# A graph layer on one core: messages of a group made ahead of adding the last group's sums, with two banks of sums and two one-hot buffers

**Profiler page.** The page is one execution under the profiler, slowest core; times in us unless marked ns, Lnnn a source line. Parts: engine busy times, 40 slices in busy tenths (PEclk is TensorE's granted clock), DMA queues, the critical chain, the costliest instruction groups (busy, mean ns, idle before and its releaser), DMA issues.

```text
span 796.2 us, 12778 instructions
## 1 busy us (share of the span) xinstructions
PE 634.0 (80%) x3279; PEld 516.3 (65%) x3280; DVE 526.6 (66%) x1295; ACT 184.8 (23%) x651; POOL 453.1 (57%) x511
## 2 busy tenths in 40 slices
PE   3885777677787677889788789786658999999995
PEld 2652565565676566557566566655547899999994
DVE  8714565565556575565756675656649991999994
ACT  2533111111111211111112112202223523332331
POOL 4217777777677777667767677676702260343314
PEclk9997678888868988787969788868868999999998
DMA  7258455545455555445545445553400002001000
GB/s 224 85 126 248 124 135 135 136 135 135 123 135 133 134 135 134 103 116 135 132 111 138 115 124 134 120 132 102 108 1 1 1 2 84 28 27 34 30 19 29
DMA packets 61659, 81.61 MB, mean 103 GB/s; under 512 B 30893, under 2 KB 42299, under 8 KB 61469
## 3 DMA queue, kind: packets, MB, share of 16 engines
q0 software_dynamic: 18816, 52.21, 24.6%
q1 hardware_dynamic: 41597, 27.41, 12.7%
q10 hardware_dynamic: 1184, 1.18, 0.5%
HBM read 74.11 MB, written 6.64 MB: 101 GB/s over the span
## 4 chain that ended last, share of the span: by engine, by line
DVE 26%; PE 23%; POOL 22%; issue 19%; DMA 4%; DVEq 2%; ACT 1%; ACTq 1%; POOLq 0%; SPq 0%
POOL G L392 22%; PE ps L500 9%; DVE xnT L1161 5%; DVE xnT L1164 5%; DMA G<-htab,srcr 4%; PE ps L624 3%; PE ps L611 2%; PE ps L572 2%; PE ps L435 2%; DVE msg L950 1%; DVE stats L805 1%; DVE G L1106 1%; DVE x L1110 1%; PE ps L448 1%; PE ps L570 1%
## 5 line engine op out<-in xcount | busy, mean ns | idle before, releaser
L392 POOL DMA_INDIRECT G<-htab,srcr x392 | 374.6, 956 | 154.2 <-issue 129.8
L500 PE MATMUL ps<-msg,oh 128*128 128x260 f32 x784 | 249.2, 487 | 70.2 <-DVE oh L964 70.2
L500 PEld LDWEIGHTS ps<-msg,oh 128*128 128x128 f32 x784 | 191.7, 251 | 122.2 <-issue 80.3
L950 DVE TENSOR_TENSOR msg<-G,ps 128x1024 f32<-128x1024 f32 x98 | 119.1, 1215 | 9.6 <-ACT ps L728 4.5
L611 PEld LDWEIGHTS ps<-xnT,w 128*128 128x128 f32 x800 | 95.1, 195 | 3.9 <-issue 1.8
L611 PE MATMUL ps<-xnT,w 128*128 128x128 f32 x800 | 95.6, 279 | 2.1 <-ACT wide L786 1.6
L624 PE MATMUL ps<-w,wide 128*128 128x256 f32 x400 | 90.7, 380 | 2.4 <-DVE acc L1130 2.4
L624 PEld LDWEIGHTS ps<-w,wide 128*128 128x128 f32 x400 | 74.0, 190 | 12.2 <-issue 3.2
L410 POOL TENSOR_SCALAR G<-acc,mw 128x256 f32<-128x256 f32 x23 | 21.2, 923 | 94.0 <-DVE mw L1169 34.4
L727 ACT ACTIVATE msg<-et,negR 128x32 f32<-128x32 f32 x49 | 15.7, 321 | 228.2 <-DVE rj L945 220.1
L964 DVE TENSOR_TENSOR oh<-ps,dmod 128x512 f32<-128x512 f32 x96 | 65.7, 684 | 0.0
(11 more groups left out here) (154 smaller groups left out, 706.1 us busy)
## 6 DMA issues: line engine op xcount, KB each, us to landing
dstb<-dstu_d SPq DMA_DIRECT2D x49, 256.0 KB
G<-htab,srcr POOLq DMA_INDIRECT x392
htab<-hst SPq DMA_DIRECT2D x25, 130.0 KB, 2.3
out<-G SPq DMA_DIRECT2D x24, 128.0 KB, 1.7
w<-in_L_ffn_w SPq DMA_DIRECT2D x4, 512.0 KB
kT<-w_d SPq DMA_DIRECT2D x1, 1600.0 KB, 6.4
x<-in_x SPq DMA_DIRECT2D x2, 640.0 KB, 9.5
srcr<-in_src SPq DMA_DIRECT2D x48, 4.0 KB
```

What stands on the lines that cost most here:

```text
L392: gp.indirect_dma_start(G[:, q % RING, k, :], None, htab, bass.IndirectOffsetOnAxis(ap=srcr[:, q, k:k + 1], axis=0)).then_inc(s_g[q % RING ...
L500: m = pe.matmul(ps[:, 3, 0:ROW], oh[:, k, :], msg[:, k, :], start=(k == 0), stop=(k == TILES - 1))
L950: dve.tensor_tensor(msg[:, tiles, 0:HF].rearrange("p k (h o) -> p k h o", h=HEADS), G[:, q % RING, tiles, 0:HF].rearrange("p k (h o) -> p ...
```

**Old kernel.**

| what | before |
|---|---|
| median of three runs | 794.91 us |
| the profiled execution's own time | 797.97 us |
| span of its profile | 796.2 us |
| TensorE busy (x3279) | 634.0 us, 80% |
| VectorE busy (x1295) | 526.6 us, 66% |
| GpSimd busy (x511) | 453.1 us, 57% |
| ScalarE busy (x651) | 184.8 us, 23% |
| gathers L392, x392 | 374.6 us busy, 956 ns each |
| first gather starts, last gather ends | 58.23 us, 576.00 us |
| sums L500, x784 recorded | 249.2 us busy, 487 ns each |
| granted TensorE clock, 200 to 500 us | 0.81 |
| granted TensorE clock, 580 to 796 us | 0.95 |

**Task.**

```python
h = jnp.einsum('ni,hio->hno', x, W)                     # x is the layer-normed input
e = attn_src[:, src_idx] + attn_dst[:, dst_idx]
e = jnp.where(e >= 0, e, 0.2 * e) * edge_weight[None, :]
e_exp = jnp.exp(e - jnp.max(e))
denom = jax.ops.segment_sum(e_exp.T, dst_idx, num_segments=num_nodes).T
alpha = e_exp / (denom[:, dst_idx] + 1e-10)
msg = h[:, src_idx] * alpha[..., None]
out = jax.vmap(lambda m: jax.ops.segment_sum(m, dst_idx, num_segments=num_nodes))(msg)
```

**Modification.** The sums of even and odd groups go to two PSUM banks, and the logits' partial products of both share bank 0. The one-hot matrix gets two buffers; that of the next group is made before the next group's logits, always for the modulo form; a group that visits whole blocks makes its own anew and counts them with onehot_block. VectorE makes both halves of the messages at once at the start of a step, then adds the sums of the group before. ScalarE takes the exponentials before it splits the sums of the group before. TensorE waits for the sums of two groups before, not of the last one. The loads of the edge lists wait for the running maximum instead of the one-hot matrix.

```diff
--- before.py
+++ after.py
@@ -146,7 +146,7 @@
         gsc = free[:, 0:BODY * D].rearrange("p (j n) -> p j n", j=BODY)
         ob = free[:, (BODY + 2) * D:(BODY + 6) * D].rearrange("p (j n) -> p j n", j=4)
         msg = sb("msg", [P, TILES, ROW])
-        oh = sb("oh", [P, TILES, P])
+        oh = sb("oh", [P, 2, TILES, P])
         ohT = sb("ohT", [P, 2, GE], BF16)
         et = sb("et", [P, TILES * HEADS])
         rm = sb("rm", [P, 1])
@@ -204,6 +204,12 @@
 
 
 
+        def logits_of(p):
+            return ps[:, 0, p * P:p * P + WP * TILES]
+
+        def sums_of(p):
+            return ps[:, 3 - 2 * p, 0:ROW]
+
         exq = ps[:, 7, 256:256 + 4 * TILES].rearrange("p (k h) -> p k h", k=TILES)
         iotap = ps[:, 7, 384:512]
         FIRST_BATCHES = ((0, 1), (1, BODY - 1))
@@ -291,11 +297,11 @@
                     sp.wait_ge(S["rows_staged"], t + 1)
                     sp.dma_start(htab[t * P:(t + 1) * P, :], hst[:, t % BODY, :]).then_inc(s_tab[t % BODY], 16)
 
-                m, row = registers(sp, 1, 0)
+                m, row = registers(sp, 2, 0)
 
                 def step(g, q, side=None):
                     if g is None or g >= LISTS:
-                        sp.wait_ge(S["onehot_last"], m)
+                        sp.wait_ge(S["running_max"], m)
                         sp.sem_inc(S["sp_go"], 1)
                         sp.reg_add(m, m, 1)
                     r = sp.snap(row, min_val=0, max_val=NG - 2) if g is None else g
@@ -363,7 +369,7 @@
             gp.memset(ctxT[:, :], 0.0).then_inc(S["constants_ready"], 1)
 
             for name, c in dict(pair_taken=1, mix_added=1, added_last=1, summed_last=1, max_kept_last=1, columns_block=1, attn_dst_block=1,
-                                onehot_block=1, summed_block=1, added_block=1, factor_block=1, max_kept_block=1, added_first=1,
+                                summed_block=1, added_block=1, factor_block=1, max_kept_block=1, added_first=1,
                                 factor_first=1, max_kept_first=1, sums_split=2).items():
                 gp.sem_inc(S[name], c)
 
@@ -466,21 +472,21 @@
             pe.wait_ge(S["attn_dst_split"], 1)
             pe.wait_ge(S["xnT_ready"], NB)
 
-            cursor, expanded, visited = registers(pe, 0, 1, 1)
+            cursor, expanded, visited, marked = registers(pe, 0, 1, 1, 0)
             regs = [registers(pe, 0, 0, 0) for _ in range(LISTS)]
 
             def add_dst(p, b, columns):
 
                 for k in range(TILES):
 
-                    m = pe.matmul(ps[:, p, WP * k:WP * (k + 1)], ohT[:, columns, k:GE:TILES], ad3[:, bass.ds(b, 1), :, :].rearrange("p a j h -> p (a j h)"),
+                    m = pe.matmul(ps[:, 0, p * P + WP * k:p * P + WP * (k + 1)], ohT[:, columns, k:GE:TILES], ad3[:, bass.ds(b, 1), :, :].rearrange("p a j h -> p (a j h)"),
                                   start=False, stop=False, skip_group_check=True)
                 return m
 
             def expand(g):
 
                 first, _, last = blocks_of(pe, regs, g % LISTS)
-                pe.matmul(ps[:, g % 2, 0:WP * TILES], zrow[:, 0:P], zrow[:, 0:WP * TILES], start=True, stop=False, skip_group_check=True)
+                pe.matmul(logits_of(g % 2), zrow[:, 0:P], zrow[:, 0:WP * TILES], start=True, stop=False, skip_group_check=True)
                 with pe.If(first < last):
                     with pe.Fori(first, last) as b:
                         pe.reg_add(expanded, expanded, 1)
@@ -495,28 +501,34 @@
 
                 pe.matmul(ps[:, 2, 0:P], rm[:, 0:1].to_broadcast([P, P]), ident[:, :], start=True, stop=True).then_inc(S["max_turned"], 1)
 
-            def add_messages(tiles):
+            def add_messages(p, tiles):
                 for k in tiles:
-                    m = pe.matmul(ps[:, 3, 0:ROW], oh[:, k, :], msg[:, k, :], start=(k == 0), stop=(k == TILES - 1))
+                    m = pe.matmul(sums_of(p), oh[:, p, k, :], msg[:, k, :], start=(k == 0), stop=(k == TILES - 1))
                 return m
 
             def sums(g):
 
                 _, start, last = blocks_of(pe, regs, g % LISTS)
+                p = g % 2
                 with pe.If(start < last):
                     with pe.Fori(start, last) as b:
                         pe.wait_ge(S["added_block"], visited)
                         pe.reg_add(visited, visited, 1)
-                        pe.wait_ge(S["onehot_block"], visited)
-                        add_messages(range(TILES)).then_inc(S["summed_block"], 1)
+                        pe.reg_add(marked, marked, 1)
+                        pe.wait_ge(S["onehot_block"], marked)
+                        add_messages(p, range(TILES)).then_inc(S["summed_block"], 1)
+
+                    pe.reg_add(marked, marked, 1)
+                    pe.wait_ge(S["onehot_block"], marked)
                 pe.wait_ge(S["added_block"], visited)
-                pe.wait_ge(S["added_last"], g + 1)
+                if g >= 2:
+                    pe.wait_ge(S["added_last"], g)
                 pe.wait_ge(S["messages_half"], g + 1)
                 pe.wait_ge(S["onehot_half"], g + 1)
-                add_messages(range(HALF))
+                add_messages(p, range(HALF))
                 pe.wait_ge(S["messages_ready"], g + 1)
                 pe.wait_ge(S["onehot_last"], g + 1)
-                add_messages(range(HALF, TILES)).then_inc(S["summed_last"], 1)
+                add_messages(p, range(HALF, TILES)).then_inc(S["summed_last"], 1)
 
             load_ranges(pe, regs, cursor, 0)
             expand(0)
@@ -688,7 +700,7 @@
             for i in range(NB // BODY):
                 exponentiate(i)
 
-            n, n1, cursor, blocks, joined, made = registers(act, 1, 2, 0, 1, 1, 1)
+            n, n0, cursor, blocks, joined, made = registers(act, 1, 0, 0, 1, 1, 1)
             regs = [registers(act, 0, 0, 0) for _ in range(LISTS)]
 
             def rescale(f, p, b, done, count, fdone):
@@ -702,12 +714,14 @@
             def split_sums(q):
 
                 first, start, _ = blocks_of(act, regs, q)
+                act.wait_ge(S["added_last"], n0)
+                act.sem_inc(S["act_go"], 1)
                 with act.If(first < start):
-                    act.wait_ge(S["summed_last"], n1)
+                    act.wait_ge(S["summed_last"], n)
                     act.sem_inc(S["act_go"], 1)
-                    group = act.snap(n, min_val=1, max_val=NG) - 1
+                    group = act.snap(n0, min_val=1, max_val=NG) - 1
                     for half in range(2):
-                        act.activation(parts[:, half, :], ps[:, 3, 0:ROW], ACT.Copy, scale=mask[:, half, bass.ds(group, 1)]).then_inc(S["sums_split"], 1)
+                        act.activation(parts[:, half, :], sums_of(q % 2), ACT.Copy, scale=mask[:, half, bass.ds(group, 1)]).then_inc(S["sums_split"], 1)
 
             def take_pairs(q):
 
@@ -726,6 +740,8 @@
                 e = et[:, :].rearrange("p (k h) -> p k h", k=TILES)
                 act.activation(msg[:, :, HF:ROW], e, ACT.Exp, bias=negR[:, p:p + 1])
                 act.activation(exq, e, ACT.Exp, bias=negR[:, p:p + 1]).then_inc(S["exp_ready"], 1)
+                if g != 0:
+                    split_sums((q - 1) % LISTS)
                 act.wait_ge(S["max_kept_last"], n)
                 act.wait_ge(S["max_kept_first"], joined)
                 act.sem_inc(S["act_go"], 1)
@@ -744,9 +760,8 @@
                 rescale(fsc, p, last, "factor_last", n, "max_kept_last")
                 if side:
                     side(q)
-                split_sums(q)
                 act.reg_add(n, n, 1)
-                act.reg_add(n1, n1, 1)
+                act.reg_add(n0, n0, 1)
             act.wait_ge(S["masks_ready"], 2)
             act.wait_ge(S["iota_taken"], 1)
             unrolled(step, FIRST)
@@ -755,6 +770,7 @@
             act.activation(M[:, :, :], ps[:, 5, 0:KC * D].rearrange("p (c n) -> p c n", c=KC), ACT.Copy).then_inc(S["m_taken"], 1)
             looped(act, 1 + TURNS, LOOPS - 1, step)
             unrolled(step, TAIL)
+            split_sums((NG - 1) % LISTS)
             act.wait_ge(S["max_kept_last"], n)
             act.wait_ge(S["max_kept_block"], blocks)
             act.wait_ge(S["max_kept_first"], joined)
@@ -899,7 +915,7 @@
             dve.tensor_scalar(mask[:, 1, :], low[:, :], part[:, 0:1], None, ALU.is_gt).then_inc(S["masks_ready"], 1)
 
 
-            n, n1, cursor, lists, rows, marked, visited, joined, parts_made, u, mixed = registers(dve, 1, 2, 0, 0, 0, 1, 1, 1, 2, 0, 1)
+            n, n0, n1, n2, cursor, lists, rows, marked, visited, joined, parts_made, u, mixed = registers(dve, 1, 0, 2, 3, 0, 0, 0, 1, 1, 1, 2, 0, 1)
             regs = [registers(dve, 0, 0, 0) for _ in range(LISTS)]
 
             def columns(q):
@@ -925,7 +941,7 @@
                 if q % RING == 0:
                     dve.reg_add(rows, rows, 16 * TILES)
                 dve.wait_ge(S["attn_dst_last"], ready)
```

(53 more changed lines are left out.)

**Estimate beforehand.** The prediction took GpSimd's gathers to set the edge stage's pace, their 490 us fixed. From 794.9 us it took 12 us of waits and 3 us at the stage's end, giving 780 us, range 773 to 789.

**Effect.** Change in run time: -1.4%.

The kernel with the change takes 782.73 us (median of 4 runs, 781.04 to 784.68), the kernel before 793.9 us (median of 4 runs, 791.26 to 796.22). The ratio is 0.9857, with a 95% interval of 0.9816 to 0.9898: 11.2 us less. The profiled execution took 783.45 us, its span is 781.6 us.

The account below looks back on a forecast made before the run.

Parts of the forecast that it names:

- GpSimd sets the pace of the edge stage: Edge stage: 392 gathers, each 0.95 us plus 0.30 us of issue, make 490 us that the change can't shorten.
- Adds and split taken out of the path from the turned maximum to the first message: Edge stage, each group: of 3.4 us from turned maximum to first message, the change removes 1.3 to 1.9 us.
- 12 us back from GpSimd's waits: Gather stretch: of 16 us GpSimd really waits for messages, 12 us return because sums and next maximum come earlier.
- 3 us at the end of the stage: After the last gather, 18 us of bare chain: two groups' chains lose about 2 us each, less some, 3 us.
- The one-hot matrix ahead: Edge stage, between the message halves: making the one-hot early takes 0.7 us out of the second half's path.
- The way to a slower kernel: After the gathers: TensorE's clock left at 0.81 costs 33 us, ending at 813 us; chance of over 0.5% slower 0.06.

**Why the prediction was nearly right, and what it mis-sized.**

The forecast was 780 us with a range of 773 to 789; measured were 782.73 us against 793.9 us. The forecast gain was 14.9 us, the measured one 11.2 us. That they lie so close is in part luck, as the parts below show: the largest term did not come the way it was forecast, while the end of the stage gave more than forecast and parts that had no price gave 2.8 us.

**The main cause.** The new order of work carries about two thirds of the gain. A kernel with everything of the change but the new order and the new place of the one-hot matrix took 790.97 us; with the new order as well it took 783.64 us, which is 7.3 us less; with the one-hot matrix made ahead too, 782.73 us. By the other way round, a kernel with all of the change but the order took 789.92 us, so the order is worth 7.2 us there, and the one-hot matrix 0.9 or 1.1 us, which can't be told from nothing. The order pays in full only with the second bank of sums: with the new order but a single bank the kernel took 788.09 us, so 5.4 us of the gain go again if TensorE has to wait for the adds. The remaining 2.8 us (793.8 to 790.97) belong to other parts of the change: the spare buffers, the logits' bank, or the edge lists being loaded after the maximum. Which of them is open.

**GpSimd sets the pace of the edge stage: right.** The 392 gathers at 1.25 us are 490 us in every kernel. Between the first profile of before and that of after, the gather stretch shrank by what the waits shrank: from 517.8 to 508.5 us with real waits from 15.9 to 6.7 us. Against a second profile of before (513.5 us) it shrank by 5.0 us, of which 3.3 us are waits; most of the rest is that the gathers themselves took 2.3 us longer in that execution (376.6 against 374.3 us busy).

**Adds and split taken out of the path from the turned maximum to the first message, 1.3 to 1.9 us: right.** In the group in which the forecast read 3.4 us, the way is 3.45 to 3.49 us in the four profiles with the old order and 1.70 to 1.73 us in the four with the new one. In the last group it went from 2.60 to 1.34 us. From the end of one group's sums to the start of the next, the last pair of groups went from 4.40 to 2.67 us; 0.48 us of these 1.73 us come from the one-hot matrix. The split alone is a small part: moved back ahead of the exponentials, it put them 0.36 instead of 0.04 us behind the maximum, where the kernel before had 0.90 us, and left the time at 783.93 us.

**12 us back from GpSimd's waits: this is the step that failed, in its size and in its cause.** The forecast took 16 us of waits as the price of the long path. First, that figure came from one profiled execution, which lay 4 us above the kernel's median; a second profile of the same kernel had 10 us. Second, 4.7 us of either could not be reached: the wait when the ring's first buffer is used again, and the wait when the dense attention's context is taken, are there in every kernel tried, 3.7 to 6.1 us together. Third, the waits do not follow the order. With it put back alone they were 8.0 us, with the order and the one-hot matrix put back 6.0 us, and with the whole change 6.7 us.

Without those two fixed waits, 11.3 and 5.3 us are left in the two profiles of before and 0.5 us after the change, but 3.7 us with the order put back. They are 1.7 us both with only the one-hot matrix put back and with the order put back too. So one pair of profiles gives the order about 3 us of waits and another pair none. What else shortened them, another part of the change or the variation from execution to execution, stays open. That little could be won there has a likely reason, though no run isolates it: before the change the last groups' sums already followed each other in 9.83 and 9.85 us, when eight gathers take 10.0 us. Four of the five other long waits of the first profile (before gathers 273, 305, 337 and 369) stand at every fourth group, for messages of a group two behind TensorE's double portion of dense attention; the second profile has its long ones before gathers 273, 337 and 385.

**3 us at the end of the stage: right in mechanism, too small.** After the last gather nothing hides the chain, and it went from 18.15 (18.28 in the second profile) to 12.70 us. Without the last two groups' sums themselves, whose length varies with the granted clock, this stretch is 18.15 - 5.43 - 6.04 = 6.68 us before (6.74 in the second profile) and 12.70 - 6.21 - 3.74 = 2.75 us after: 3.9 us by the change and 1.5 us by the sums' length. Of the 3.9 us, 1.7 are the shorter way between the last two groups' sums, and 2.2 are the head start: the last-but-one group's sums start 2.46 us before the last gather ends, not 0.24 us. Reckoned in the same way the stretch is 3.72 us with the one-hot matrix back in its old place, 3.06 us with ScalarE's split ahead of the exponentials, 5.23 us with the old order, 6.54 us with both put back and 8.64 us with one bank. The order is worth 2.5 us (5.23 to 2.75) or 2.8 us (6.54 to 3.72) in this row. This is the part of its 7 us that the profiles place; the rest they don't. In one pair of them 2.8 us more lie in the length of the last two sums (12.71 us with the old order, 9.95 us with the whole change).

**The one-hot matrix ahead, 0.7 us of the second half and the start of the sums: overrated.** It does bring the sums 0.5 us nearer to the messages (1.48 instead of 1.96 us), and about 1 us at the end of the stage (2.75 against 3.72 us), and no more of the time.

**The way to a slower kernel did not come.** The feared lower TensorE clock after the gathers stayed away: granted 0.95 before and 0.96 after in that stretch, and from the last add to the end 202.05 and 202.42 us.

The medians in terms: 2.8 us from the other parts, 7.3 us from the order, 0.9 us from the one-hot matrix, 11.0 of 11.2 us. These are differences along one row of kernels, so they add up by themselves; that the order and the one-hot matrix are worth nearly the same in the other sequence (7.2 and 1.1 us) is the test of them. The forecast had 12 us from the waits and 3 us from the end.

**What to carry to other kernels.**

When a loop is paced by one engine's issue (here 10.0 us of gathers a group) and another chain is nearly as long, put first in each step what releases others, here the exponentials and messages, and last what nobody waits for, here the adds; a second accumulator is what keeps that order from stalling TensorE. Count only waits that recur in a second profile before pricing their removal, set aside those that belong to a phase's start, and don't put the rest down to one part of a change before that part has been undone alone: here the waits stayed short when it was. Look apart at the stretch after the last piece of the pacing work: there each microsecond of the chain counts, while in the steady state a path that was 1.7 us shorter in every profile with the new order moved the waits by 3 us at most.

**What the runs showed of the hardware.**

GpSimd stands still for 2.2 to 4.0 us just before its 114th, 226th and 338th gather, in all eight profiles, with no releaser in the trace. The distance is 112 gathers each time, whatever the kernel. After the change (timeline of GpSimd, idle before each gather in brackets):

```profile
204.89 0.95 POOL L398 DMA_INDIRECT G<-htab,srcr  x1 [2.40 <-issue]
...
351.19 0.94 POOL L398 DMA_INDIRECT G<-htab,srcr  x1 [2.40 <-issue]
...
497.60 0.94 POOL L398 DMA_INDIRECT G<-htab,srcr  x1 [3.83 <-issue]
```

The three together are 7.1 to 8.6 us in each of the seven kernels. The cause was not looked for.

The same 16 sums took 3.74 us at a granted clock of 1.00 and 6.79 us in a window at 0.55, and which of the last groups got which changed from profile to profile of nearly the same work. Two profiles of the kernel before have 5.43 and 6.04 us for the last group and 6.11 and 5.43 us for the one before it. The Trainium skill, "TensorE: Matmul & The Clock Gate", section "What's actually happening", says that the granted clock has only two states, half and full; the two durations are near those two levels (1.2 and 2.4 GHz), and values between, such as 0.60, would then be windows that hold both. Between the profiles of nearly the same work one group's sums differ by up to 3.05 us.
